# Attention taken in steps of two head pairs instead of one, with the first layer norm's scaling on ScalarE

### What does this kernel compute?

```python
q, k, v = (einsum('qdh,bcd->bhcq', M, x) * s for M, s in ((Q, sq), (K, sq), (V, sv)))
att = where(causal, q @ k.T / 64, -inf)
y = softmax(att) @ v
x = layernorm(x + einsum('dvh,bhcv->bcd', W, y) * c)
top2 = top_k(softmax(x @ Wg), 2)            # weights brought to a sum of 1
x = layernorm(x + sum over top2 of w * (silu(x @ W1[e]) * (x @ W3[e])) @ W2[e])
```

### What was edited?

A step is now two head pairs, u = 0 and 1, each with its own S, qk, p and pT buffers. On TensorE a step has both scores, the transposes of the first pair of the step before, the projection of the next step's first pair, the other transposes, the other projection, both values, and one of the batch's four value projections. There are 4 steps in a batch. The exponentials of a pair wait for all four maxima of the pair, the reciprocal for all four exponentials. The two pairs' y share one PSUM bank, now also the mix's, and leave it with one copy. The centring and scaling of x1, two operations on GpSimd before, are one small VectorE operation (the shift) and two ScalarE activations.

```diff
-    V_AT = {1: 0, 2: 1, 4: 2, 5: 3}
+    QB = NP // 2
# ScalarE
+        def exps(at, u):
+            n = at.pair(0, u)
+            wait(act, pT_done, (n - 3) * 2)
+            wait(act, rinv_done, n - 1)
+            act.wait_ge(max_done, n * 4 + 4)
+            for h in range(2):
+                for c, (o, w) in enumerate(PIECES):
+                    nc.scalar.activation(p_sb[at.par(0)][u][:, h * PH + o:h * PH + o + w], S[u][:, h * BANK + o:h * BANK + o + w],
+                                         ACT.Exp, bias=nmax[u][:, h, c:c + 1], scale=-1.0,
+                                         accum_out=rsum[u][:, h, c:c + 1]).then_inc(p_ready, 1)
+
+        def normalise(at):
...
+            act.wait_ge(shift_done, b + 1)
+            for t in range(TC):
+                last = nc.scalar.activation(x1_cur[j][:, t], r_sb[j][:, t], ACT.Identity, bias=shift[j][:, t:t + 1],
+                                            scale=rstd[j][:, t:t + 1])
+            last.then_inc(x1_ready, 1)
         def step(at):
-            if at.has(-4):
-                y_copy(at, -4)
             aux_copy(at)
-            if at.has(0):
-                exps(at, 0)
-            if at.has(1):
-                qk_copy(at, 1)
-            if at.has(0):
-                exps(at, 1)
+            for u in range(2):
+                if at.has(0):
+                    exps(at, u)
+                if at.has(1):
+                    qk_copy(at, 1, u)
+                if u == 0 and at.s == 2 and at.has_batch(-1):
+                    normalise(at)
...
+            if at.has(-1):
+                y_copy(at, -1)
+            if at.has_batch(at.v_off()) and at.has(0):
+                v_copy(at.batch(at.v_off()), at.bpar(at.v_off()), (at.s + 1) % QB)
# VectorE
+        def invert(at, u):
+            n = at.pair(0, u)
+            dve.wait_ge(p_ready, n * 4 + 4)
+            wait(dve, p_scaled, n - 1)
+            nc.vector.reciprocal(rinv[u][:].rearrange("p h c -> p (h c)"), rsum[u][:].rearrange("p h c -> p (h c)")).then_inc(rinv_done, 1)
         def step(at):
+            if at.has(0):
+                maxima(at, 0)
+            if at.s == 2 and at.has_batch(-1):
+                shifts(at)
             if at.has(-1):
-                invert(at, -1, 1)
-            if at.hp == 4 and at.has_batch(-1):
+                copy_pT(at, -1, 0)
+            if at.has(0):
+                invert(at, 0)
+                maxima(at, 1)
+            if at.s == 1 and at.has_batch(-1):
                 residual(at)
+            if at.has(-1):
+                copy_pT(at, -1, 1)
             if at.has(0):
...
+                invert(at, 1)
# TensorE
         def step(at):
             if at.has(0):
-                pe.wait_ge(qk_ready, at.pair(1))
+                scores(at, 0)
+                scores(at, 1)
+                pe.wait_ge(v_evac, at.step(0) + 1)
             aux(at)
-            if at.has(0):
-                scores(at)
-            if at.has(-2):
-                transpose_p(at, -2)
+            if at.has(-1):
+                transpose_p(at, -1, 0)
+            if at.s == 1 and at.has_batch(-1):
+                mix(at)
             if at.has(1):
                 aux_gone(at)
-                project(at, 1)
-            if at.has(-3):
-                values(at, -3)
-            if at.hp == 3 and at.has_batch(-1):
-                mix(at)
+                project(at, 1, 0)
+            if at.has(-1):
+                transpose_p(at, -1, 1)
+            if at.has(1):
+                pe.wait_ge(qk_ready, at.pair(1, 1))
+                project(at, 1, 1)
+            if at.has(-1):
+                values(at, -1, 0)
+                values(at, -1, 1)
+            if at.has_batch(at.v_off()) and at.has(0):
+                if at.has(1):
+                    pe.wait_ge(qk_ready, at.pair(2, 0))
+                v_chunk(at.batch(at.v_off()), at.bpar(at.v_off()), (at.s + 1) % QB)
```

More of the change, by code:

```diff
@@ L46, in attention_phase @@
     NP = H // 2
-    CHOOSE, GATES, ASSIGN, SCATTER = NP, NP + 2, NP + 3, NP + 4
+    QB = NP // 2
+    CHOOSE, ASSIGN, SCATTER = QB, QB + 2, QB + 2
     VC = 4
-    V_AT = {1: 0, 2: 1, 4: 2, 5: 3}
-    PB = 4
     TC = C // P
@@ L75, in attention_phase @@
     nmax = [sb(f"nmax{i}", [P, 2, 2]) for i in range(2)]
-    p_sb = [sb(f"p_sb{i}", [P, 3 * C]) for i in range(PB)]
+    p_sb = [[sb(f"p_sb{i}{u}", [P, 3 * C]) for u in range(2)] for i in range(2)]
     pT_sb = [sb(f"pT_sb{i}", [P, 3 * C]) for i in range(2)]
@@ L132, in attention_phase @@
     ones_b = sb("ones_b", [P, P], BF16)
-    x1_cen = [sb(f"x1_cen{i}", [P, TC, D]) for i in range(2)]
+    shift = [sb(f"shift{i}", [P, TC]) for i in range(2)]
     neghalf = sb("neghalf", [P, TC])
@@ L142, in attention_phase @@
     YZ = ctx.enter_context(nc.psum_tensor("psYZ", [P, 512], F32))
-    Y, Z = YZ[:, 0:C], YZ[:, C:C + TC * D]
+    Z = YZ[:, 0:TC * D]
     BANK = 512
@@ L179, in attention_phase @@
     rstd_done = sem("rstd_done")
-    cen_done = sem("cen_done")
+    shift_done = sem("shift_done")
     x1_ready = sem("x1_ready")
@@ L225, in __init__, with step, pair @@
             self.i, self.k, self.first, self.last = i, k, first, last
-            self.kb, self.hp = k // NP, k % NP
-        def pair(self, off):
-            return self.i * (2 * NP) + (self.k + off)
+            self.kb, self.s = k // QB, k % QB
+        def step(self, off):
+            return self.i * (2 * QB) + (self.k + off)
+        def pair(self, off, u):
+            return self.i * (4 * QB) + ((self.k + off) * 2 + u)
         def has(self, off):
-            return (not self.first or self.k + off >= 0) and (not self.last or self.k + off < 2 * NP)
+            return (not self.first or self.k + off >= 0) and (not self.last or self.k + off < 2 * QB)
         def batch(self, off):
@@ L239, in has_batch, with batch_of, v_off, has_route @@
             return (not self.first or self.kb + off >= 0) and (not self.last or self.kb + off < 2)
[L241 to L247, removed]
+        def batch_of(self, off):
+            return (self.k + off) // QB - self.kb
+        def v_off(self):
+            return 1 if self.s == QB - 1 else 0
+        def has_route(self, k):
+            return self.k % (2 * QB) == k and not (self.first and self.k < 2 * QB)
         def trip(self):
-            return self.i + (self.k // (2 * NP) - 1)
-        def hp_of(self, off):
-            return (self.k + off) % NP
+            return self.i + (self.k // (2 * QB) - 1)
+        def hp(self, off, u):
+            return (self.k + off) % QB * 2 + u
         def batch_trip(self, off):
             return self.i + (self.kb + off) // 2
-        def par(self, off, n=2):
-            return (self.k + off) % n
+        def par(self, off):
+            return (self.k + off) % 2
         def bpar(self, off):
@@ L265, in trips @@
     def trips(eng, step, tail):
-        for k in range(2 * NP):
+        for k in range(2 * QB):
             step(At(0, k, True, False))
         with eng.Fori(1, TRIPS - 1) as i:
-            for k in range(2 * NP):
+            for k in range(2 * QB):
                 step(At(i, k, False, False))
-        for k in range(2 * NP + tail):
+        for k in range(2 * QB + tail):
             step(At(TRIPS - 1, k, False, True))
-    DRAIN = 2 * NP
+    DRAIN = 2 * QB
     @block.sync
@@ L294, in step @@
         def step(at):
[L295 to L298, removed]
+            if at.first:
+                for n in (2 * at.k, 2 * at.k + 1):
+                    if n + RAW < len(pieces):
+                        sp.wait_ge(f_ready, n + 1)
+                        load_piece(n + RAW)
+            if at.s != 0:
                 return
@@ L320, in _ @@
                          w2[e].rearrange("(a p) c -> p a c", p=P)).then_inc(w2_landed, 16)
-        trips(sp, step, 1 + NP)
+        trips(sp, step, 1 + QB)
         sp.wait_ge(w2_landed, 16 * E)
@@ L376, in scatter, with scale @@
                                          in_=entry[:, g], in_offset=None).then_inc(lists_written[g], 16)
[L378 to L382, removed]
+        def scale(at, u):
+            p = p_sb[at.par(0)][u][:].rearrange("p (h k) -> p h k", h=2)
+            pool.wait_ge(rinv_done, at.pair(0, u) + 1)
             for h in range(2):
-                wait_alone(pool, consts, (rinv_done, n * 2 + (h + 1)))
                 for c, (o, w) in enumerate(PIECES):
-                    last = nc.gpsimd.tensor_tensor(p[:, h, o:o + w], p[:, h, o:o + w], rinv[j][:, h, c:c + 1].to_broadcast([P, w]),
+                    last = nc.gpsimd.tensor_tensor(p[:, h, o:o + w], p[:, h, o:o + w], rinv[u][:, h, c:c + 1].to_broadcast([P, w]),
                                                    ALU.mult)
-                last.then_inc(p_scaled, 1)
+            last.then_inc(p_scaled, 1)
         def split(b, j, n_trip):
@@ L397, in step @@
         def step(at):
[L398 to L407, removed]
-            if at.has(0):
-                scale(at)
-            if at.first:
```

(204 more changed lines are left out.)

### Where does the old version spend its time?

One profiled execution on the slowest core, in us unless ns is written; L12 is line 12 of the kernel. 1 busy time (PEld: TensorE's weight loads), 2 busy tenths in 40 slices (PEclk: granted clock), 3 DMA queues, 4 the chain that ended last, 5 costly groups with the idle time before them and its releaser, 6 DMA issues. The chain is left out here.

```text
span 1678.9 us, 43450 instructions
## 1 busy us (share of the span) xinstructions
PE 1500.8 (89%) x11448; PEld 1218.8 (73%) x11448; DVE 949.8 (57%) x4025; ACT 1013.7 (60%) x3446; POOL 1044.8 (62%) x1672
## 2 busy tenths in 40 slices
PE   6999999999999999999999999999199999999930
PEld 4777777777777777777777777776188888888830
DVE  4666667667576766667566665756333333333327
ACT  5766666666566666666666665665056666666626
POOL 6856475665657666465665646566366666666637
PEclk9999999999999999999999999999689999999975
DMA  7100000000000000000000000000022241111134
GB/s 217 33 11 11 10 10 19 10 10 10 10 10 20 10 10 10 10 10 16 13 10 10 10 10 10 10 14 5 6 48 49 50 148 49 48 47 49 45 126 186
DMA packets 67620, 58.38 MB, mean 35 GB/s; under 512 B 30736, under 2 KB 56464, under 8 KB 67472
## 3 DMA queue, kind: packets, MB, share of 16 engines
q1 hardware_dynamic: 53136, 33.79, 7.1%
q0 software_dynamic: 13184, 18.85, 4.1%
q10 hardware_dynamic: 1152, 4.19, 0.6%
HBM read 38.49 MB, written 18.30 MB: 34 GB/s over the span
## 5 line engine op out<-in xcount | busy, mean ns | idle before, releaser
L386 POOL TENSOR_TENSOR p_sb<-p_sb,rinv 128x256 f32<-128x256 f32 (+1 forms) x1024 | 492.5, 506 | 402.2 <-DVE rinv L546 401.5
L496 ACT ACTIVATE p_sb<-psS,nmax 128x256 f32<-128x256 f32 (+1 forms) x1024 | 423.0, 424 | 306.1 <-DVE nmax L589 304.3
L589 DVE CUSTOM_DVE_ANT_0 psS<-psS,mask 128x256 f32<-128x256 f32 (+1 forms) x1024 | 336.1, 391 | 136.1 <-PE psS L734 130.9
L553 DVE COPY pT_sb<-psPT 128x384 f32<-128x384 f32 x512 | 283.9, 554 | 9.2 <-PE psPT L745 4.8
L734 PE MATMUL psS<-qk_sb 64*128 64x256 f32 (+1 forms) x2048 | 239.9, 353 | 13.5 <-ACT qk_sb L447 13.5
L734 PEld LDWEIGHTS psS<-qk_sb 64*128 64x128 f32 x2048 | 182.4, 188 | 87.7 <-issue 39.0
L745 PE MATMUL psPT<-ident,p_sb 128*128 128x128 f32 x1536 | 231.6, 286 | 6.3 <-POOL p_sb L386 6.0
L766 PE MATMUL psYZ<-pT_sb,v_sb 128*64 128x256 f32 (+1 forms) x2048 | 225.0, 341 | 0.5 <-ACT yT_sb L468 0.5
L496 ACT ACTIVATION_READ_ACCUMULATOR p_sb<-psS,nmax 128x1 f32 x1024 | 212.7, 208 | 0.0
L745 PEld LDWEIGHTS psPT<-ident,p_sb 128*128 128x128 f32 x1536 | 165.4, 142 | 42.4 <-issue 5.7
L946 POOL DMA_INDIRECT y<-y_sb,slots x136 | 133.5, 981 | 89.9 <-ACT y_sb L972 86.1
(11 more groups left out here) (140 smaller groups left out, 2715.8 us busy)
## 6 DMA issues: line engine op xcount, KB each, us to landing
xT_raw<-in_xT SPq DMA_DIRECT2D x32, 128.0 KB, 2.2
x_res<-in_x SPq DMA_DIRECT2D x32, 128.0 KB, 2.3
w_raw<-in_w SPq DMA_DIRECT2D x16, 256.0 KB, 5.7
x<-x_cur SPq DMA_DIRECT2D x32, 128.0 KB, 1.9
x_all<-x SPq DMA_DIRECT2D x4, 1024.0 KB, 10.9
ya<-y SPq DMA_DIRECT2D x8, 512.0 KB, 5.0
yb<-y SPq DMA_DIRECT2D x8, 512.0 KB, 5.9
out<-o ACTq DMA_DIRECT2D x8, 512.0 KB, 2.7
```

What stands on the lines that cost most here:

```text
L386: last = nc.gpsimd.tensor_tensor(p[:, h, o:o + w], p[:, h, o:o + w], rinv[j][:, h, c:c + 1].to_broadcast([P, w]), ALU.mult)
L496: nc.scalar.activation(p_sb[at.par(0, PB)][:, h * PH + o:h * PH + o + w], S[j][:, h * BANK + o:h * BANK + o + w], ACT.Exp, bias=nmax[j][:, ...
L553: nc.vector.tensor_copy(pT_sb[at.par(off)][:, h * PH:h * PH + PH], PT[:, h * BANK:h * BANK + PH]).then_inc(pT_evac, 1)
L589: nc.vector.tensor_tensor_reduce(out=s_ap, in0=s_ap, in1=mask[:, 2 * P - w:], scale=1.0, scalar=3.0e38, op0=ALU.add, op1=ALU.min, accum_ou ...
```

### How fast was the old version?

| what | before |
|---|---|
| time, median of 3 runs | 1685.1 us (1680.33 to 1691.27) |
| time of the profiled execution | 1680.64 us |
| its span | 1678.9 us |
| TensorE busy, of the span | 1500.8 us (89%) |
| VectorE, ScalarE, GpSimd busy | 949.8, 1013.7, 1044.8 us |
| 200 to 600 us of the span: TensorE busy | 380.13 us of 400, granted clock 1.00 |
| 200 to 1100 us: score matmuls (L734) | 1584, which at 8 a pair is 198 pairs, 4.55 us a pair, 36.4 us a batch |

### What happened to the run time?

Slower: a run takes 3.6% more time than it did.

| what | before | after |
|---|---|---|
| median of 4 runs | 1682.71 us (1680.23 to 1691.27) | 1744.36 us (1743.44 to 1744.69) |
| ratio, 95% interval | | 1.0356 (1.0317 to 1.0396) |
| span of the profiled execution | 1678.9 us | 1741.7 us |
| TensorE busy, 200 to 600 us | 380.13 us, 3074 matmuls | 352.60 us, 2913 matmuls |
| granted clock, 200 to 600 us | 1.00 | 1.00 |

The forecast was slower, 1785 us, range 1745 to 1825. The direction came true, the loss was 62 us and not 102, and the median lies 0.6 us under the range. The granted clock is the same on both sides, so it is not the reason.

A forecast was written before the change was run, and what follows sets the result against it. A ring through three engines, not TensorE, was taken to bound attention: 3 x 9.1 + 10.9 + 1.0 = 39.2 to 39.7 us a batch instead of 36.4, costing 90 to 105 us over 32 batches; forecast 1785 us, range 1745 to 1825.

The forecast's parts named there:

- hand-overs of the one projection bank: Follow-up rival: TensorE's new order, with three hand-overs of psT a step, sets the 9.0 us; no chance given.
- The ring and its step: Attention step without mix: waits through three engines, from scores to next scores, sum to 9.1 us, against 7.8 before.
- the second pair: Attention step, after the first reciprocal: its maxima and exponentials take 1.4 and 1.65 us.
- its copy and TensorE's start: Attention step, second pair: copying q and k takes 0.6 us and waking TensorE 0.24 us.
- the value projection: On TensorE before the next scores: adds 0.87 us to the step.
- The mix: Once a batch: its 3.59 us now partly fills a stall, making its step about 10.9 us.
- the extras of a batch: Added to a batch's four steps: 1.0 us for x1's activations and routing together.
- x1's two activations: On ScalarE's part of the chain of waits: add 0.5 us a batch.
- routing: In the attention batches: adds perhaps 0.5 us a batch.
- a plain pair's pace: Attention before the change: waits through three engines set about 3.5 us; TensorE's own work almost fills it.

### Why was the prediction right in direction and 40 us too high?

**The main cause, shown.** Grouping two head pairs in a step was not what made the kernel slower; two waits were, the exponentials' for four maxima instead of two and the second pair's maxima for the first pair's reciprocal. In a step without the mix the engines waited for one another in one ring of 9.02 us: scores, four maxima, four exponentials, reciprocal, the second pair's four maxima, its four exponentials, copy of q and k, value projection, scores. With nothing but the first reciprocal moved behind the second maxima, the kernel took 1671.5 us instead of 1744.4, 0.9948 of the kernel before. With nothing but the exponentials waiting for two maxima instead of four, it took 1670.1 us (0.9946). With both, 1655.1 us (0.9866, 0.9838 to 0.9893). TensorE's order was the same in all of these, so neither that order nor its hand-overs of the one projection bank explain the loss.

**The ring and its step: right.** The forecast put the step at 9.1 us from the trace before; the trace after shows 9.02 us in a batch without routing and 9.49, 8.94 and 9.12 us in one with it. The terms agree one by one: 1.06 us to the maxima (1.05 forecast), 1.41 to the exponentials (1.3), 1.75 for four of them (1.65), 0.24 for the reciprocal (0.2), 1.41 and 1.59 for the second pair (1.4 and 1.65), 0.67 for its copy and TensorE's start (0.84), 0.89 for the value projection (0.87). The forecast's own terms add to 8.96 and not to 9.1, and two times 0.80 is 1.60 and not 1.65; both slips are small.

**The mix.** The forecast had 10.9 us for its step, since the mix would partly fill a stall; it was 10.6 us. The stall is filled: before, the mix added 3.4 us to its step (7.65 us, against 4.24 us for the same pair of the first batch, which has no mix), after the change 1.6 us.

**What failed: the extras of a batch, x1's above all.** The forecast added 0.5 us for x1's two activations, on the ground that they stand on ScalarE's part of the ring, and 0.5 us for routing. Its sum for a batch was 39.2 to 39.7 us; no term stands behind the upper 0.5 us, and 1785 us goes by the upper part. A batch took 37.9 us in the mean (half of the 75.84 us of two batches, one trip of the loop). Of the 1.3 us under the lower end the activations are 0.45, the routing 0.25, the mix 0.3 and the three plain steps 0.25. Over 32 batches that is 41 us.
- The activations cost next to nothing in the steady steps, and here the mechanism was wrong. They run behind the first copy of q and k, where ScalarE waits for the second maxima anyhow: 0.89 us of them, and it still sat idle for 0.42 us before the next exponential. With x1 put back on GpSimd a trip was 75.75 us against 75.84, so they cost 0.05 us a batch. An operation of an engine in the ring isn't in the ring if it falls into that engine's own wait.
- The routing was in both sides of the comparison, rightly, and cost 0.25 us a batch after the change: a trip is 75.84 us where twice the batch without routing (3 x 9.02 + 10.6) would be 75.3. Behind this small number stands an exchange that the forecast did not see. Before, a batch without routing took 34.8 us and a trip 72.6 us, so 3.0 us of a trip came with routing. Most of them fell on one step, which took 5.8 to 7.6 us where its like without routing took 4.2. In it VectorE stood still before a reciprocal. By the program that reciprocal waits for GpSimd to have scaled the pair before, and GpSimd was at its scatters of the token lists around it:

```profile
225.66 0.17 DVE L546 RECIPROCAL rinv<-rsum 128x2 f32<-128x2 f32 x1 [2.83 <-POOL p_sb L386]
...
297.34 0.17 DVE L546 RECIPROCAL rinv<-rsum 128x2 f32<-128x2 f32 x1 [3.37 <-issue]
```

Of the 12 waits of this kind between 200 and 1100 us, one in each trip, only the first is put down to GpSimd; the other 11 (40.7 us, `issue`) name nothing that the profile shows, and the row at 297.34 starts 1.5 us after GpSimd's scaling had ended. So that the scatters are the cause is likely and was not tested by a run.

So the ring costs 2.9 us a batch without routing (37.7 against 34.8), 5.8 us a trip, of which 2.5 us come back from the routing: net 3.2 us a trip, or about 52 us over 16 trips.

**What was left out: the start.** At the scores of the 19th pair (107.55 us after, 90.35 us before) the changed kernel was already 17.2 us behind. The first scores start 3.8 us later (17.6 against 13.9 us), since two projections and a value projection stand ahead of them. The first batch, which has no mix to fill the ring's stall, takes 38.35 us (17.64 to 55.99) against 32.91 us before (13.87 to 46.78), 5.4 us more. A wait of VectorE for the reciprocal deviation in the second batch costs 4.5 us: the step takes 13.62 us, and 9.09 us with x1 put back on GpSimd. The ring makes the other 3.5 us. From there to the last step's scores the gap grew by 49.9 us (67.1 - 17.2). The end gave 4.3 us back: from the last step's scores to the end 514.5 us (1741.7 - 1227.2) against 518.8 us (1678.9 - 1160.1), 2.9 us of them before the expert phase reads its first slots (1276.6 and 1212.4 us). In all 62.8 us, the difference of the spans. So the sum for the steady batches was at least 41 us too high, and what was left out hid about 11 us of it (62.8 less 52): that the time came so near to the range was in part luck.

**Why the forecast read the bound right.** TensorE was busy for 380 of 400 us before and still did not set a plain pair's pace; a ring through three engines did, and TensorE sat idle for 0.24 us in it. The Trainium skill, Perfetto Trace Analysis, section Identifying the Most-Contended Engine, says that matmul busy time is a poor measure of how near TensorE is to its limit and that MFU and the busy share of the weight loads serve better. This case agrees: between 200 and 600 us the kernel before had TensorE busy for 380.1 us with 3074 matmuls, and the fastest kernel, with both waits changed, for 372.6 us with 3158. The weight loads were busy 299.8 us before, 75% of the stretch, and 302.7 us. They are the steadier measure, not an exact one: over the kernels of this case they took 95 to 98 ns a matmul, the matmuls' own busy time 118 to 124 ns.

### What carries over to other kernels?

Before regrouping work over several engines, write down the ring that leads from one step's first instruction to the next step's, with starts from the trace; each place where a group of waits is made one wide wait lengthens it by the work that could have overlapped. On an engine that takes its instructions in order, put what waits longest for others (here a 0.18 us reciprocal) behind independent work: the exchange of two lines took the ratio from 1.036 to 0.995, about 70 us. Before charging an operation to a ring, look whether it falls into a wait of its own engine: x1's 0.89 us did, and cost 0.05. And take the baseline apart by kinds of batch before comparing sums with its average, since a stall that it holds may not be in the new order: 3.0 us of routing in two batches became 0.5 us, and 2.0 us once the ring was short again.

### What did the runs show that I had not expected?

- Moving the reciprocal alone and narrowing the exponentials' wait alone shorten a trip of two batches by the same 4.62 us (75.84 to 71.22), both together only by 5.62 us: once one wait is gone, the next bound is 1 us a trip away. With the narrowed wait alone the last wait before the value projection is that of the second pair's values for its transposed p (36.2 us of TensorE's weight loads between 200 and 1100 us); with both it is gone.
- TensorE's busy time fell while it did more: 380.1 us of 400 before, 372.6 us with both edits, at 2.7% more matmuls. The likely reading is that waits shorter than a matmul's modelled tail hide in busy time; it was not tried.
- In the kernel before, VectorE stood still for 2.8 to 4.2 us once in every trip between 200 and 1100 us, at a reciprocal that waits for GpSimd's scaling of p while GpSimd issues scatters of about 1 us each. GpSimd's busy share (62%) does not point there, and that the scatters are the cause was not tested.
